# Sinkhorn in two parts: the first 14 pairs start in the drain, the last two join 14 steps later

## The chip, the cores and the metric

The kernel runs on one core of one Trainium2 chip. The metric is the device time of one execution in microseconds. Its engines are TensorE (PE; PEld are its weight loads), VectorE (DVE), ScalarE (ACT), GpSimd (POOL) and SyncE (SP), which issues the transfers. Each works through its own queue in order and waits there for semaphores.

## What is computed

The input x has 32 batches of 64 rows of 512 numbers, ctx has the same shape. A windowed cross attention with 8 heads is added to x (residual 1). Then each of the 2048 tokens, cut into 4 streams of 128, is mixed; this is the part that the change concerns:

```python
x = x + tanh(g_xattn) * xattn(layernorm(x), ctx, ...)
xn = layernorm(x);  x_norm = xn * rsqrt(mean(xn * xn) + eps)
H_res  = sinkhorn_log(x_norm @ W_res.T + base)     # 4x4 per token, 50 iterations, tau 0.1
H_pre, H_post = softmax(x_norm @ W_pre.T + ...), softmax(x_norm @ W_post.T + ...)
H_res = (1 - g) * I + g * H_res                    # g = sigmoid(gate)
y = einsum('btnc,btn->btc', xn_streams, H_pre) @ W_branch
x = x + tanh(g_ffn) * (einsum('btij,btjc->btic', H_res, xn_streams)
                       + einsum('btc,btn->btnc', y, H_post))
```

## The kernel before

The work is cut into 16 pairs of batches (128 rows each). A software pipeline over the pairs does the attention, residual 1 and the statistics, stores the normalised rows and leaves 24 logits per token in `logit`. Its last steps, with pairs 14 and 15 alone in it, are called the drain here.

Then, for all 16 pairs at once, VectorE goes through a chain of small operations (`link`, each waits for the one ahead of it): deviations (L787 to L794), logits times deviation plus base (L801, L802), the first Sinkhorn iteration in logarithms with ScalarE (L806 to L832), the gates `g_tok` (L835, L837). This is the prologue.

The other 49 iterations are the Sinkhorn loop: 98 halves, in turn over columns and rows of the 4x4 matrices `m4`. The 16 pairs lie in three streams (5, 5 and 6 pairs; 80, 80 and 96 elements per partition). In a half VectorE multiplies a stream by reciprocals (L850) and sums (L841 rows, L844 columns), ScalarE makes the next reciprocals as exp(-ln(sum)) (L1048, L1053). VectorE's order is scale 0, scale 1, sum 0, sum 1, scale 2, sum 2; ScalarE's is ln 0, ln 1, exp 0, exp 1, ln 2, exp 2.

Beside the loop TensorE and GpSimd prepare the branch y. The gates are brought from tokens to rows by 16 products with a selection matrix (`to_rows`, L586), copied by ScalarE (L1080), spread to a block-diagonal `gbd` by GpSimd (L1143); TensorE multiplies (L601, `mixed_transposed`), ScalarE copies (L1070, `copy_mixed`), TensorE multiplies with W_branch (L609, `branch_products`), ScalarE copies again (L1074, `copy_branch`), GpSimd adds the mean (L1149). ScalarE's queue holds these copies between iterations of the loop, from iteration 8 on: mixed copy n after iteration 8 + 2n, branch copy n three iterations later. TensorE's order is mixing n + 1, then branch product n. The last four pairs keep their branch product in PSUM and are multiplied near the loop's end, once 93 of the halves are done.

After the loop the coefficients `h_tok` are made for all pairs (L878, L880), brought to rows (L586 again), copied (L1087), spread by VectorE (L900) and GpSimd (L1168) in turn, multiplied with the rows (L619, `rows_mixed`), added up by VectorE (L889, L893) and stored.

A matmul of 32-bit numbers shows as two records. In the tile names of the trace the views of one tensor carry the tensor's name (`z_all` for the attention's outputs as well).

Of the kernel before, what the change touches and what calls it, by code (L numbers as in the profile page):

```python
# [74 lines left out]
K_ID, K_MASK, K_TOK, K_HEAD = 0, P, P + KW, 2 * P + KW  # L75
# [5 lines left out]
KEPT = 4  # L81
LATE = 5
COPIES = 8
UNROLL = 7
assert (ITERS - 1) % UNROLL == 0

# [48 lines left out]
def build(nc, x, ctxin, small, consts, pick_rows, w5, wl, wb, out, xn_dram):  # L135
    with ExitStack() as ctx:
# [9 lines left out]
        def sem2(name):  # L146
# [45 lines left out]
        hbd = [sb(f"hbd{b}", [P, QT, TR, NS]) for b in range(2)]  # L192
        gbd = [sb(f"gbd{b}", [P, QT, TR, NS]) for b in range(2)]
# [13 lines left out]
        o_ps = pb("o_ps", [P, 2, 512])  # L207
        a_ps = pb("a_ps", [P, 512])
        b_ps = pb("b_ps", [P, 512])
        l_ps = a_ps[:, 0:NLOG]  # L210
        sums_k, lns_k, recs = ([t[:, c * 64:c * 64 + PAIRS * NS].rearrange("p (a n) -> p a n", n=NS)
                                for t in (o_ps[:, 0], o_ps[:, 1], b_ps[:])] for c in range(3))
        def keys_ps(s):
            return o_ps[:, 0] if s.fixed and s.p == 0 else b_ps[:]

        m_ps = [s_ps[k // BANKS][:, (k % BANKS) * GT * V:(k % BANKS + 1) * GT * V].rearrange("p a k -> p (a k)")
                for k in range(NG * BANKS)]

# [20 lines left out]
        vec_b, act_b = sem("vec_b"), sem("act_b")  # L239
# [3 lines left out]
        u_mm, u_ev = sem("u_mm"), sem("u_ev")  # L243
        g_rdy, gz_mm, gz_ev, y_rdy = sem("g_rdy"), sem("gz_mm"), sem("gz_ev"), sem("y_rdy")
# [6 lines left out]
        def run_pairs(eng, program, after_first=lambda: None):  # L251
# [11 lines left out]
            for i in range(PAIRS // 2 - 2, PAIRS // 2 + 1):  # L263
                for c in range(2):
                    program(Step(i, c))

# [16 lines left out]
        cuts = [PAIRS * k // STREAMS for k in range(STREAMS + 1)]  # L283
        streams = [slice(cuts[k], cuts[k + 1]) for k in range(STREAMS)]
        whole = slice(0, PAIRS)
# [10 lines left out]
        def flat(t):  # L296
# [4 lines left out]
        h_bd = hbd + gbd  # L301
        tok_mask = consts_sb[:, K_TOK:K_TOK + P].rearrange("p (t i) -> p t i", i=NS).unsqueeze(1)\
            .broadcast_to([P, QT, TR, NS])

        def run_mix(eng, program, per=2, peeled=1):

            for i in range(peeled):
                for c in range(per):
                    program(Step(i, c, per))
            with eng.Fori(peeled, PAIRS // per) as i:  # L310
                for c in range(per):
                    program(Step(i, c, per))
# [60 lines left out]
        with nc.Block() as block:  # L373
# [270 lines left out]
            def _(v):  # L644
# [207 lines left out]
                for k in range(STREAMS):  # L852
                    sum_rows(k)
# [382 lines left out]
```

## Time and profile before

| | us |
|---|---|
| median of 3 executions | 398.61 (398.37 to 398.73) |
| profiled execution | 398.27 |
| span of the profiled execution, first to last instruction | 396.5 |
| VectorE busy | 326.3 (82%) |
| TensorE busy | 260.1 (66%) |
| ScalarE busy | 221.4 (56%) |
| GpSimd busy | 197.9 (50%) |
| mean granted TensorE clock | 0.87 of 2.4 GHz |

The profile is of one execution; its span leaves 1.77 us of the execution's time outside. A row of a timeline gives the start from the span's begin, the duration and, in brackets, how long the engine had been idle and who released it. Rows that follow each other with the same line are merged (x2).

### The profile page before, as it was taken

The page shows a single profiled execution, that of the slowest core. Times are in us where ns is not written, and L with a number is a line of the kernel's source. Part 1 is how long each engine was busy: PE and PEld are TensorE (multiplying, and loading weights), DVE is VectorE, ACT ScalarE, POOL GpSimd, SP SyncE. Part 2 cuts the span into 40 slices and gives each one's busy share as a digit, 9 for nine tenths or more (in the row PEclk, how much of TensorE's full clock was granted, in tenths as well). Part 3 has the DMA queues.
Part 4 walks back from the last instruction along what each step waited for, and adds up shares of the span by engine and source line. Part 5 has one row for each costly group of instructions (what it writes and reads, how often), then busy time and mean ns, then how long its engine had stood idle before and what let it go on. Part 6 is the DMA issues. An engine that isn't in the chain of part 4 may idle for free.

```text
span 396.5 us, 14571 instructions
## 1 busy us (share of the span) xinstructions
PE 260.1 (66%) x5216; PEld 188.2 (47%) x5216; DVE 326.3 (82%) x903; ACT 221.4 (56%) x922; POOL 197.9 (50%) x318
## 2 busy tenths in 40 slices
PE   3467788889888988898887651707455554402794
PEld 0234455455545654655555431606344454302694
DVE  6378898888988888889788547997888988999595
ACT  4355556654575457555663312776787777877200
POOL 8546487667776787678755310005444444000162
PEclk9999999999999999999999865555788886555999
DMA  5254425553544345544433018700000000000058
GB/s 194 52 141 128 132 63 154 143 152 68 146 149 142 93 131 144 144 108 117 120 100 94 28 54 224 201 2 0 0 1 2 1 0 0 1 0 2 0 164 261
DMA packets 27866, 36.20 MB, mean 91 GB/s; under 512 B 4768, under 2 KB 13216, under 8 KB 27808
## 3 DMA queue, kind: packets, MB, share of 16 engines
q1 hardware_dynamic: 27808, 35.39, 31.7%
q8 instruction: 41, 0.67, 0.8%
q14 instruction: 17, 0.14, 0.1%
HBM read 17.65 MB, written 8.39 MB: 66 GB/s over the span
## 4 chain that ended last, share of the span: by engine, by line
DVE 37%; issue 19%; POOL 17%; ACT 14%; PE 9%; POOLq 1%; DVEq 1%; DMA 1%; ACTq 0%
DVE m L850 9%; POOL q_bd L359 7%; DVE negmax L678 6%; DVE o_ps L844 5%; PE s_ps L619 4%; POOL z_all L1101 3%; DVE b_ps L844 3%; DVE prob L683 2%; DVE stats L722 2%; POOL x_res L1135 2%; ACT v_sb L971 2%; ACT prob L924 2%; DVE o_ps L841 2%; ACT z_all L1074 2%; PE b_ps L563 2%
## 5 line engine op out<-in xcount | busy, mean ns | idle before, releaser
L601 PE MATMUL a_ps<-gbd,xr_all 128*128 128x128 f32 x128 | 26.3, 371 | 47.2 <-ACT xn L1070 17.7
L700 DVE STREAM_TRANSPOSE prob_t<-prob 128x1024 f32<-128x1024 f32 x32 | 39.9, 1246 | 17.8 <-ACT prob L924 17.8
L924 ACT ACTIVATE prob<-prob 128x1024 f32<-128x1024 f32 x32 | 33.9, 1059 | 31.5 <-DVE prob L683 31.5
L359 POOL TENSOR_SCALAR q_bd<-z_all,small_sb,consts_sb 128x512 f32<-128x512 f32 x62 | 47.4, 782 | 7.1 <-ACT z_all L984 7.1
L1101 POOL TENSOR_TENSOR z_all<-o_all,rden 128x512 f32<-128x512 f32 x32 | 34.0, 1064 | 25.7 <-ACT rden L937 25.6
L601 PEld LDWEIGHTS a_ps<-gbd,xr_all 128*128 128x128 f32 x128 | 22.8, 268 | 50.3 <-POOL gbd L1143 45.0
L683 DVE TENSOR_TENSOR prob<-s_ps,negmax 128x1024 f32<-128x1024 f32 x32 | 39.2, 1225 | 5.8 <-DVE negmax L678 5.5
L850 DVE TENSOR_TENSOR m<-m,o_ps 128x80 f32<-128x80 f32 x196 | 37.1, 230 | 8.0 <-ACT o_ps L1053 7.4
L678 DVE TENSOR_REDUCE negmax<-s_ps 128x32 f32<-128x1024 f32 x32 | 38.4, 1199 | 2.9 <-PE s_ps L476 2.9
L494 PE MATMUL o_ps<-v_bd,prob_t 128*32 128x68 f32 x2048 | 37.5, 224 | 4.7 <-issue 2.4
L476 PEld LDWEIGHTS s_ps<-k_bd,q_bd 64*64 64x64 f32 x2048 | 33.5, 137 | 14.0 <-issue 14.0
L494 PEld LDWEIGHTS o_ps<-v_bd,prob_t 128*32 128x32 f32 x2048 | 32.1, 108 | 17.0 <-issue 12.3
L1048 ACT ACTIVATE o_ps<-o_ps 128x20 f32<-128x20 f32 x196 | 30.9, 179 | 14.6 <-DVE o_ps L844 9.9
L1143 POOL TENSOR_TENSOR gbd<-consts_sb,g_row 128x512 f32<-128x512 f32 x16 | 20.2, 1263 | 36.6 <-ACT g_row L1080 34.2
L476 PE MATMUL s_ps<-k_bd,q_bd 64*64 64x64 f32 x2048 | 38.0, 224 | 0.0
L563 PE MATMUL b_ps<-z_all,w_sb 128*64 128x256 f32 x256 | 33.3, 405 | 3.7 <-DVE z_all L692 3.2
L1149 POOL TENSOR_TENSOR z_all<-z_all,g_row 128x512 f32<-128x512 f32 x12 | 12.6, 1048 | 35.0 <-ACT z_all L1074 35.0
L469 PE MATMUL s_ps<-mask_bf,ident_bf 128*128 128x512 bf16 x64 | 19.8, 391 | 12.8 <-POOL q_bd L359 12.8
L1053 ACT ACTIVATE o_ps<-o_ps 128x20 f32<-128x20 f32 x196 | 27.4, 170 | 0.0
L944 ACT ACTIVATE k_bd<-b_ps,bk_head,consts_sb 128x512 f32<-128x512 f32 x30 | 21.7, 774 | 6.6 <-PE b_ps L548 6.6
L609 PE MATMUL s_ps<-wb_sb,xr_t 128*128 128x128 f32 x64 | 12.2, 359 | 19.9 <-issue 19.9
L1168 POOL TENSOR_TENSOR hbd<-consts_sb,h_row 128x512 f32<-128x512 f32 x4 | 4.9, 1235 | 40.1 <-ACT h_row L1087 37.7
(141 smaller groups left out, 697.1 us busy)
## 6 DMA issues: line engine op xcount, KB each, us to landing
v_bd<-v_t SPq DMA_DIRECT2D x64, 72.2 KB, 2.2
x_in<-x SPq DMA_DIRECT2D x16, 256.0 KB, 3.1
ctx_in<-ctx SPq DMA_DIRECT2D x16, 256.0 KB, 3.4
x_res<-x SPq DMA_DIRECT2D x16, 256.0 KB, 3.8
xn_scratch<-xn SPq DMA_DIRECT2D x16, 256.0 KB, 3.0
out<-z_all SPq DMA_DIRECT2D x16, 256.0 KB, 2.8
v_bd<-v_t SPq DMA_DIRECT2D x64, 36.1 KB, 2.3
v_bd<-v_t SPq DMA_DIRECT2D x64, 34.0 KB, 2.0
```

Source lines behind the costliest of these rows:

```text
L359: ins = eng.tensor_scalar(q_bd[s.b][:, :, k, :], q_sb[s.b].rearrange("p (a t) -> p a t", t=TB), small_sb[:, C_BQ:C_BQ + 1], side_mask[:, k ...
L476: mm = pe.matmul(s_ps[n.g][halves[b ^ j], (j * GT + e) * V:(j * GT + e + 1) * V, :], q_bd[s.b][halves[b], tb].rearrange("p u t -> p (u t)" ...
L494: mm = pe.matmul(o_ps[c:c + 32, e // (GT // 2), at:at + QD * HW].rearrange("p (a w) -> p a w", w=HW), prob_t[n.b][:, j, e, h].rearrange("p ...
L563: mm = pe.matmul(b_ps[halves[b]].rearrange("p (e j t) -> p j e t", j=BANKS, t=TB)[:, x], w5_sb[:, 3 + x, u * C:(u + 1) * C], o_c[m1.b].rea ...
L601: mm = pe.matmul(a_ps[:, c], row(xr_all, s)[:, c], gbd[s.b][:, t].rearrange("p a i -> p (a i)"), start=True, stop=True)
L678: v.tensor_reduce(negmax[n.b][:], s_ps[n.g][:], AX.X, ALU.max, negate=True).then_inc(mx, 1)
L683: v.tensor_tensor(prob[n.b][:], s_ps[n.g][:], negmax[n.b][:].unsqueeze(2) .broadcast_to([P, BANKS * GT * V, KW]), ALU.add).then_inc(sub, 1)
L700: v.transpose(prob_t[n.b][:].rearrange("p j e h u t -> p (j e h u t)"), prob[n.b][:].rearrange("p a k -> p (a k)")).then_inc(tr, 1)
L844: v.tensor_reduce(sums_k[k][:, streams[k]], cols(m4, streams[k]), AX.X, ALU.add).then_inc(red[k], 1)
L850: v.tensor_tensor(m4[:, g], m4[:, g], over(recs[k], g), ALU.mult).then_inc(mul[k], 1)
L924: a.activation(prob[n.b][:], prob[n.b][:], ACT.Exp, scale=SCALE).then_inc(ex, 1)
L1101: pool.tensor_tensor(o_t[m.step.b][:, m.g].rearrange("p (e w) -> p e w", w=U * HD), o_all[m.b][:].rearrange("p e a w -> p (e a) w")[:, :, ...
```

## The change

The pairs are cut in two parts, `parts = [0:14, 14:16]`, and the streams are now 7, 7 and 2 pairs.

- Prologue and drain: the prologue of part 0 runs on VectorE in the drain, with the last turned output, residual, statistics and normalisation of pairs 14 and 15 between its links. ScalarE's queue of the drain is written out the same way.
- Loop: streams 0 and 1 start alone. Between their first 14 halves VectorE goes through the prologue of part 1, one half at each `pause`. From half 14 on each main half n is followed by half n - 14 of stream 2. All loops over halves are unrolled. When the main streams have finished, stream 2 has 14 halves left. Four of them go first; the others alternate with the outputs of the finished pairs.
- Gates and coefficients to rows: per part; gates go through `b_ps`, coefficients in products over 32 rows into four banks, with the diagonal written by GpSimd into `logit` and multiplied ahead of time.
- Mixing and output products: in two halves of 64 rows (`HR` = 16 tokens), `gbd` and `hbd` are half as wide. Three pairs (`KEPT`) instead of four keep their branch product in PSUM.
- The copies on ScalarE: gate rows of part 0 after half 3, of part 1 after iteration 4 of the joint loop; branch copy n one iteration after mixed copy n.
- Loads of the normalised rows: three of four are issued in the drain.

```diff
-KEPT = 4
+MAIN = PAIRS - 2
+EARLY = 14
+KEPT = 3
+PLAIN = MAIN - KEPT
...
-        cuts = [PAIRS * k // STREAMS for k in range(STREAMS + 1)]
-        streams = [slice(cuts[k], cuts[k + 1]) for k in range(STREAMS)]
+        parts = [slice(0, MAIN), slice(MAIN, PAIRS)]
+        streams = [slice(0, MAIN // 2), slice(MAIN // 2, MAIN), parts[1]]
...
+                def gates_to_rows(g):
+                    n, a = NG1, parts[g].stop - parts[g].start
+                    pe.wait_ge(vec_b[g], VB["g"])
+                    for t in range(QT):
+                        for j in range(NS):
+                            c0 = t * P + NS - 1 - j
+                            mm = pe.matmul(b_ps[:, t * a * n:(t + 1) * a * n].rearrange("p (a k) -> p a k", k=n),
+                                           pick_sb[:, c0:c0 + P], g_tok[:, parts[g], j, :], start=(j == 0), stop=(j == NS - 1))
+                    mm.then_inc(g_mv, 1)
+
+                def rows_of_tokens(g, src, first):
+                    for j in range(NS):
+                        for t in range(QT):
+                            r, c0 = slice(t * TR, (t + 1) * TR), t * P + NS - 1 - j
+                            mm = pe.matmul(h_ps[:, t, parts[g]], pick_sb[r, c0:c0 + P], src[r, parts[g], j, :],
+                                           start=first and j == 0, stop=not first and j == NS - 1, skip_group_check=True)
+                    return mm
...
                     for t in range(QT):
-                        c = slice(t * P, (t + 1) * P)
-                        mm = pe.matmul(a_ps[:, c], row(xr_all, s)[:, c], gbd[s.b][:, t].rearrange("p a i -> p (a i)"),
-                                       start=True, stop=True)
+                        for e in range(2):
+                            mm = pe.matmul(banks[:, 2 + e, t * C:(t + 1) * C], row(xr_all, s)[halves[e], t * DIM:(t + 1) * DIM],
+                                           gbd[n % 2][halves[e], t].rearrange("p a i -> p (a i)"), start=True, stop=True)
...
+                gates_to_rows(0)
+                pe.wait_ge(g_row_rdy, 1)
+                for n in range(MAIN):
                     mixed_transposed(n)
-                    if 0 < n <= PAIRS - KEPT:
+                    if 0 < n <= PLAIN:
                         if n > 2:
                             pe.wait_ge(gz_ev, n - 2)
                         branch_products(n - 1, m_ps[(n - 1) % 2], False)
+                    if n == 2:
+                        pe.wait_ge(u_ev, n + 1)
+                        gates_to_rows(1)
+                        pe.wait_ge(g_row_rdy, 2)
...
+                coefficients_to_rows(0)
+                pe.wait_ge(h_row_rdy, 2)
+                for n in range(MAIN, PAIRS):
+                    mixed_transposed(n)
+                for p in range(MAIN):
+                    rows_mixed(p)
+                for n in range(MAIN, PAIRS):
+                    pe.wait_ge(out_rdy, n - KEPT + 1)
+                    branch_products(n, m_ps[n % KEPT], True)
+                pe.wait_ge(u_ev, PAIRS)
+                coefficients_to_rows(1)
+                for p in range(MAIN, PAIRS):
+                    rows_mixed(p)
...
+                early_half()
+                early_half()
+                deviations(1, early_half)
+                early_half()
+                early_half()
+                prologue(1, early_half)
...
+                sum_rows(2)
+                for n in range(EARLY, HALVES):
+                    main_half(n)
+                    last_half(n - EARLY)
...
+                coefficients(0)
+                for n in range(HALVES - EARLY, HALVES - EARLY + 4):
+                    last_half(n)
                 v.wait_ge(h_row_rdy, 1)
+                v.wait_ge(gz_mm, MAIN)
+                spread(0)
+                last_half(HALVES - EARLY + 4)
+                for n in range(HALVES - EARLY + 5, HALVES):
+                    last_half(n)
+                    rows_out(n - (HALVES - EARLY + 5))
...
-                    n, odd = divmod(it - COPIES, 2)
-                    if not odd and 0 <= n < PAIRS:
-                        copy_mixed(n)
-                    if odd and 0 <= n - 1 < PAIRS - KEPT:
-                        copy_branch(n - 1)
+                for n in range(EARLY, HALVES):
+                    main_half(n)
+                    last_half(n - EARLY)
+                    it, second = divmod(n - EARLY, 2)
+                    if second and it == 4:
+                        copy_gates(1)
+                    if second and it % 2 == 0 and it // 2 < PLAIN:
+                        copy_branch(it // 2)
+                    if second and it % 2 == 1 and it // 2 + 1 < PLAIN:
+                        copy_mixed(it // 2 + 1)
+                    if second and 0 <= it - (2 * PLAIN - 1) < KEPT:
+                        copy_mixed(it - (PLAIN - 1))
```

ScalarE's queue in the loop. Before, from the second mixed copy (L1070) to the branch copy of the pair ahead of it (L1074); L1048 and L1053 are logarithm and reciprocal, `o_ps` streams 0 and 1, `b_ps` stream 2:

```order
L1070 COPY xr_t<-a_ps 128x512
L1048 ACTIVATE o_ps<-o_ps 128x20 x2
L1053 ACTIVATE o_ps<-o_ps 128x20 x2
L1048 ACTIVATE b_ps<-b_ps 128x24
L1053 ACTIVATE b_ps<-b_ps 128x24
L1048 ACTIVATE o_ps<-o_ps 128x20 x2
L1053 ACTIVATE o_ps<-o_ps 128x20 x2
L1048 ACTIVATE b_ps<-b_ps 128x24
L1053 ACTIVATE b_ps<-b_ps 128x24
L1074 COPY z_all<-s_ps 128x512
```

After, from the third mixed copy (L1215) over one iteration (L1194, L1199; `s_ps` is stream 2) to the gate rows of part 1 (L1225) and the branch copy of the third pair itself (L1220):

```order
L1215 COPY xn<-banks 128x2x4x64
L1194 ACTIVATE banks<-banks 128x28 x2
L1199 ACTIVATE banks<-banks 128x28 x2
L1194 ACTIVATE s_ps<-s_ps 128x8
L1199 ACTIVATE s_ps<-s_ps 128x8
L1194 ACTIVATE banks<-banks 128x28 x2
L1199 ACTIVATE banks<-banks 128x28 x2
L1194 ACTIVATE s_ps<-s_ps 128x8
L1199 ACTIVATE s_ps<-s_ps 128x8
L1225 COPY g_row<-banks 128x4x10
L1220 COPY z_all<-s_ps 128x512
```

What moved: a branch copy stands one iteration behind the mixed copy of its own pair, where three lay between, and the second gate-row copy stands ahead of one of them.

TensorE's queue from the first gate rows on. Before (L586 gate rows, L601 mixing, L609 branch product):

```order
L586 MATMUL a_ps<-g_tok,pick_sb 128x80 x16
L601 MATMUL a_ps<-gbd,xr_all 128x128 x8
L609 MATMUL s_ps<-wb_sb,xr_t 128x128 x4
L601 MATMUL a_ps<-gbd,xr_all 128x128 x4
L609 MATMUL s_ps<-wb_sb,xr_t 128x128 x4
L601 MATMUL a_ps<-gbd,xr_all 128x128 x4
L609 MATMUL s_ps<-wb_sb,xn 128x128 x4
```

After (L592 gate rows, L621 mixing, L629 branch product):

```order
L592 MATMUL banks<-g_tok,pick_sb 128x70 x16
L621 MATMUL banks<-gbd,xr_all 128x64 x16
L629 MATMUL s_ps<-wb_sb,xr_t 128x128 x4
L621 MATMUL banks<-gbd,xr_all 128x64 x8
L629 MATMUL s_ps<-wb_sb,xr_t 128x128 x4
L592 MATMUL banks<-g_tok,pick_sb 128x10 x16
L621 MATMUL banks<-gbd,xr_all 128x64 x8
L629 MATMUL s_ps<-wb_sb,xn 128x128 x4
```

What moved: a second block of 16 gate products, 10 columns wide, stands between branch product 1 and mixing 3, and a mixing is eight products of 64 rows instead of four of 128.

## Rows read from the trace of the kernel before

**Rows 1.** Windows: us; busy us (x) of PE, PEld, DVE, ACT, POOL; granted clock, DMA share, GB/s.
```profile
223.00:248.70 25.70, 9.65 (x107) 6.84 (x106) 14.92 (x46) 6.02 (x22) 3.80 (x9) 0.67 0.40 117
248.70:370.00 121.30, 54.05 (x288) 50.57 (x288) 109.96 (x591) 93.87 (x617) 32.23 (x28) 0.66 0.05 15
370.00:396.50 26.50, 18.34 (x160) 18.02 (x160) 17.25 (x27) 0.37 (x1) 10.39 (x8) 0.98 0.53 159
248.80:255.90 7.10, 7.08 (x32) 6.87 (x32) 6.77 (x38) 5.46 (x39) 0.00 (x0) 0.50 0.87 240
```

**Rows 2.** VectorE's timeline in the drain; in brackets idle time and its releaser.
```profile
224.75 0.18 DVE L725 BATCH_NORM_AGGREGATE mv<-stats 128x2 f32<-128x6 f32 x1
226.84 0.71 DVE L692 STREAM_TRANSPOSE z_all<-z_all 128x512 f32<-128x512 f32 x1 [1.90 <-POOL z_all L1101]
230.88 0.75 DVE L713 SCALAR_TENSOR_TENSOR x<-b_ps,gains,x_res 128x512 f32<-128x512 f32 x1 [3.33 <-PE b_ps L563]
...
248.68 0.39 DVE L841 TENSOR_REDUCE o_ps<-m 128x20 f32<-128x80 f32 x2
```

**Rows 3.** Timeline of two undisturbed halves; start, duration, engine, line.
```profile
355.56 0.38 DVE L850 TENSOR_TENSOR m<-m,o_ps 128x80 f32<-128x80 f32 x2
...
357.21 0.37 ACT L1048 ACTIVATE o_ps<-o_ps 128x20 f32<-128x20 f32 x2
...
357.49 0.29 ACT L1053 ACTIVATE o_ps<-o_ps 128x20 f32<-128x20 f32 x2
...
357.79 0.23 DVE L850 TENSOR_TENSOR m<-m,o_ps 128x80 f32<-128x80 f32 x1
```

**Rows 4.** Groups by shape, 262 to 370 us: count, busy us, mean ns, idle before.
```profile
L850 DVE TENSOR_TENSOR m<-m,o_ps 128x80 f32<-128x80 f32 x174 | 32.9, 231 | 7.7 <-ACT o_ps L1053 7.2 <-issue 0.5
...
L850 DVE TENSOR_TENSOR m<-m,b_ps 128x96 f32<-128x96 f32 x87 | 21.2, 243 | 0.0
L844 DVE TENSOR_REDUCE o_ps<-m 128x20 f32<-128x80 f32 x86 | 21.1, 290 | 0.0
...
L841 DVE TENSOR_REDUCE o_ps<-m 128x20 f32<-128x80 f32 x88 | 16.7, 235 | 0.0
...
L844 DVE TENSOR_REDUCE b_ps<-m 128x24 f32<-128x96 f32 x44 | 14.5, 329 | 1.5
...
L841 DVE TENSOR_REDUCE b_ps<-m 128x24 f32<-128x96 f32 x44 | 11.5, 261 | 1.5
...
L1070 ACT COPY xr_t<-a_ps 128x512 f32<-128x512 f32 x8 | 4.7, 591 | 1.2 <-PE a_ps L601 1.2
```

**Rows 5.** TensorE's timeline, gate rows.
```profile
248.79 7.09 PE L586 MATMUL a_ps<-g_tok,pick_sb 128*128 128x80 f32 x32 [8.77 <-DVE g_tok L837]
```

**Rows 6.** TensorE's timeline in the loop: mixing (L601) and branch products (L609).
```profile
296.82 2.05 PE L601 MATMUL a_ps<-gbd,xr_all 128*128 128x128 f32 x8 [3.07 <-ACT xr_t L1070]
298.66 1.67 PE L609 MATMUL s_ps<-wb_sb,xr_t 128*128 128x128 f32 x8
301.91 1.13 PE L601 MATMUL a_ps<-gbd,xr_all 128*128 128x128 f32 x8 [1.58 <-ACT xn L1070]
302.88 1.06 PE L609 MATMUL s_ps<-wb_sb,xn 128*128 128x128 f32 x8
```

**Rows 7.** Timeline after the loop.
```profile
370.81 3.79 PE L586 MATMUL b_ps<-h_tok,pick_sb 128*128 128x64 f32 x32 [0.84 <-DVE h_tok L880]
...
375.10 1.58 DVE L900 TENSOR_TENSOR hbd<-consts_sb,h_row 128x512 f32<-128x512 f32 x1 [4.34 <-ACT h_row L1087]
```

**Rows 8.** Chain of work that ended last, after the loop: start, microseconds, what.
```profile
376.74 14.57 PE s_ps L619 x128
391.33 0.69 DVE z_all L893
```

**Rows 9.** TensorE's timeline: two 64-row products that write one bank (b_ps).
```profile
8.91 1.11 PE L540 MATMUL b_ps<-ctx_in,w_sb 64*64 64x512 f32 x1 [0.91 <-DVE xn L346]
8.91 1.11 PE L541 MATMUL b_ps<-ctx_in,w_sb 64*64 64x512 f32 x1
```

More of the change, by code:

```diff
@@ L73 @@
 NSMALL = C_BASE + NLOG
[L75 removed]
+K_ID, K_MASK, K_TOK, K_HEAD = 0, P, P + KW, P + KW + C
 K_SIDE = K_HEAD + V
@@ L262, in run_pairs @@
                     program(Step(i, c))
-            for i in range(PAIRS // 2 - 2, PAIRS // 2 + 1):
+            for i in range(PAIRS // 2 - 2, PAIRS // 2 + (drain is None)):
                 for c in range(2):
                     program(Step(i, c))
+            if drain is not None:
+                drain()
         def row(t, s):
@@ L840, in sum_rows @@
+                run_pairs(v, pair, clear, drain)
                 def sum_rows(k):
@@ L908, in _ @@
+                v.wait_ge(h_row_rdy, 3)
+                spread(MAIN)
+                for p in range(MAIN, PAIRS):
+                    rows_out(p)
             @block.scalar
@@ new lines, in lifted, with drain @@
+                def lifted(g):
+                    after(g, "col_ln")
+                    answer(g, a.activation(m4[:, parts[g]], m4[:, parts[g]], ACT.Exp, bias=LN_LIFT))
+                def drain():
+                    m2, m1 = Step(PAIRS // 2 - 1, 0), Step(PAIRS // 2 - 1, 1)
+                    variances(0)
+                    outputs(Group(m1, NG - 1))
+                    residual_deviation(m2)
+                    squares(0)
+                    shifted(0)
+                    residual_deviation(m1)
+                    row_logs(0)
+                    rows(m2)
+                    col_exponentials(0)
+                    logits(m2)
+                    col_logs(0)
+                    rows(m1)
+                    lifted(0)
@@ L1045, in logs @@
+                run_pairs(a, pair, gates_of_small, drain)
                 def logs(k, n):
@@ new lines, in _ @@
+                logits(Step(PAIRS // 2 - 1, 1))
+                main_half(2)
+                main_half(3)
+                squares(1)
+                copy_gates(0)
+                for n in range(4, 8):
+                    main_half(n)
+                shifted(1)
+                main_half(8)
+                row_logs(1)
+                main_half(9)
+                col_exponentials(1)
+                main_half(10)
+                main_half(11)
+                col_logs(1)
+                copy_mixed(0)
```

581 lines of the change are left out of this document (327 added, 254 removed).

## Prediction

> **What bounds the kernel now.** I read the windows first [rows 1]. The last 173.5 of the 396.5 us are 25.7 of the attention's drain and the Sinkhorn prologue, 121.3 the Sinkhorn loop and 26.5 the mixing and the stores. In the loop VectorE is busy 110 of 121.3 us, so the loop is VectorE's; in the last 26.5 us no engine is busy more than 70%, and in the drain none more than 58%. The drain is a chain of short waits: VectorE waits 3.33 us for the last output projection, then works alone [rows 2]. The loop shows as a period [rows 3]: one step ("half") is two scales, two sums, a third scale, a third sum. Two halves take 357.79 - 355.56 = 2.23 us, and VectorE is full: two 80-element scales of 0.23 us take 0.38 in a row, so the second starts 0.15 later. ScalarE's answer (two logarithms from 357.21, two exponentials from 357.49 to 357.78) is there just as VectorE wants it. The mixing of the end starts after all 98 halves [rows 7, 8].
>
> **What changes, part by part.**
>
> A. *The start.* The main 14 pairs no longer wait for pairs 14 and 15. Their first prologue step can go at 224.95 (statistics of pair 14 are done). I walk VectorE's new queue with the old durations: five links of 0.21 us to 226.0; the last turned output waits for GpSimd as now, 226.84 to 227.5 [rows 2]; five links to 228.6; ScalarE's answer 0.6; four links to 230.05; three logit operations 1.5; three more 1.0; residual and statistics of pair 15, now inside, 1.8 (to 234.3); row sums 0.45, ScalarE 0.45, three operations 1.4 (236.6); normalisation of pair 15 1.6 (238.2); the last nine operations 2.8. The first sum starts at **241.0 instead of 248.68: 7.7 us gained**. Bounds 6 to 9.
>
> B. *The period.* Main streams are now 7 + 7 pairs (112 elements) and the late one 2 pairs. Elements and instructions per half are the same, so VectorE's own bound stays 1.12 us. But the two big streams go in step, and less work (the two-pair stream) stands between their sums and their next scales. From 80 to 96 elements a scale grows 12 ns, a row sum 26, a column sum 39 [rows 4]; carried on to 112: 0.26, 0.28, 0.36 us. Column half: scales start at 0 and 0.18, sums at 0.36 and 0.615, the second ends at 0.96; ScalarE's second logarithm starts 0.03 later, the first exponential 0.09 behind that and takes 0.17, and VectorE goes 0.04 later: 1.29 us. Row half the same way: 1.15. Two halves: **2.44 us instead of 2.23**. Bounds: 2.24 (VectorE's) and 2.50. Loop: 49 x 2.44 = 119.6, plus 0.8 until the first scale: 241.0 + 120.4 = 361.4.
>
> C. *Copies and links in the loop.* A 0.59 us copy on ScalarE [rows 4] costs the old loop 0.3 us; now it stands in a gap that ScalarE has anyway (free at 0.33, wanted at 0.67, the logarithm behind it can start 0.48 after the copy does): 0.1 each, 25 of them, 2.5 us. The 32 links of the late prologue (0.21 us each) go into VectorE's gap of 0.42 per half, in bunches of 5, 5, 4, 3, 3, 1, 3, 2, 1, 3, 2: 2.6 us stick out. Sum: 366.5. (The old loop had 28 copies and six loop ends on top of 98 x 1.12: 11.5 us of its 121.3.)
>
> D. *First gate rows.* ScalarE's queue has the copy of the gate rows after only four halves; it was after sixteen. It needs TensorE's 16 products (32 records), and TensorE first waits for the logits of pair 15, which ScalarE copies after half 1: 243.3. The same block took 7.09 us [rows 5], at half clock (granted 0.50, 1.2 of 2.4 GHz) [rows 1]; ready 250.5, copied 250.9, next scale 251.3. Without it half 4 starts at 247.9. **3.4 us** in which the whole loop stands. At full clock (the same count in 3.79 us [rows 7]) nothing.
>
> E. *Copies one step apart.* This decides. After the copy of mixed rows m TensorE does the mixing of m+1, then the branch product of m, and ScalarE waits for that product in its own queue, ahead of every logarithm of the loop. Before, three iterations lay between the two copies (7.5 us), now one. From the end of the first copy to the second's turn there are 2.44 + 0.10 - 0.59 = 1.95 us. TensorE needs for the pair of groups 3.5 us when it starts at half clock (296.82 to 300.33) and 2.0 at full clock (301.91 to 303.94) [rows 6]. The mixing is now 16 records in two 64-row halves instead of 8; I take them as side by side, so the same time (two projections of 64 rows run over the same 1.11 us [rows 9]). Which clock? TensorE is now idle, from the product to the next copy's end, for 3.3 us (second copy, two halves, first copy). In rows 6 the group of 296.82 follows 3.07 us of idling and starts slow, the one after 1.58 is fast; of the eight groups between 281 and 343 us like the first, with 2.5 us or more of idling ahead, seven started slow. So 3.5. The cycle is 3.5 + 0.2 + 3.13 (copy, two halves, copy) = 6.83 instead of 5.07: 1.76 us, for nine of the ten pairs: **15.8 us**. At full clock 0.3 each, 2.6.
>
> F. *Second gate rows.* Between copies 2 and their product TensorE gets another 16 products (10 columns wide), ScalarE waits for them, copies, and waits again for mixing 3 and product 2. The 80-column block took 7.09 us for 32 records, 222 ns each at half clock, while 32 records of 64 columns took 118 ns at full clock [rows 5, 7]: twice the clock, half the time, whatever the width. So 7.1, plus 0.4 for copy and wake-ups, plus E's 1.8: **9.3 us**; at full clock 4.3.
> By the Trainium skill, page "TensorEngine Tiling (Array Packing)", Performance Considerations (Instruction Overhead), a matmul has some 60 cycles of overhead, so that one column costs as much as 60. By that alone the 32 records would take an estimated 1.6 us at half clock and F would be 3.8, D nothing. The rows here say that it is not the columns streamed that set the time.
>
> Loop end: 366.5 + 3.4 + 15.8 + 9.3 = **395.0**, against 370.0.
>
> G. *The tail.* Before: 26.5 us [rows 1], of it 3.79 for the coefficient rows [rows 7], 14.57 for 16 pairs on TensorE (0.9 each) and some 4.5 from the last sum at 392.0 to the end [rows 8]. Now the late stream has 14 halves left, and alone each takes 0.87 (a scale, a sum, two ScalarE answers in a row). Four go first (3.5), then the coefficients of pair 0 (0.7; with GpSimd beside it a spread of twice the elements took 1.58 [rows 7]), two halves (1.3), ScalarE's answer and its copy of mixed rows 14, for which TensorE stands in front of mixing 15 (1.0), mixing 15 (1.1) and the first pair's rows (1.0): first output at 8.6. Nine steps of half and output at 0.93 end at 17.1, the next five outputs are paced by TensorE (2.5), two branch products 1.8, the last coefficient rows 1.8 (32-row tiles taken four side by side), their copy and the spread 1.0, two pairs 1.8, output 0.7, store and end 3.2. That is **30**, and 26.5 were there. Bounds 27 and 40 (TensorE at half clock through the first outputs: 34; tiles not side by side: 40).
>
> Sum: 395.0 + 30 = 425.0 us of span. The profiled execution took 398.27 with a span of 396.5, and lies 0.34 under the median: **427**.
>
> **Rivals.**
> 1. *The clock stays up* (E, F and D at full clock where they can be): 427 - 13.2 - 5.0 = 409. For: the old loop had every second group at full clock. Against: the idling of 3.3 us that E itself makes.
> 2. *Narrow products are cheap, and the change is faster.* If the price goes by the columns streamed (10, 64 or 70 in place of 128), product pairs take under the 1.95 us of E, D is nothing, F some 2 us, and with a period between the bounds of B (2.34) the loop ends at 366.5 - 4.9 + 2 = 363.6; with a tail of 29 the time is 394.4, 1% under 398.6. It decides at 1.75 us for mixing plus branch product. Against: 64, 80 and 128 columns go at 118 ns (full), 222 (half) and 250 ns (half, 8 in 2.05 with the last one's run-out) a record, one rate per clock, in rows 5 to 7.
> 3. *The halves of the array do not go side by side.* Then a mixing takes 16 x 222 ns, E is 3.6 us each (+16), F +2, each output pair 1.8 instead of 0.9 (+11) and the coefficient rows +8: 464. For it one thing speaks: both halves of a pair now write the same PSUM bank. Against: the projections of rows 9 do so too, and lie side by side.
> By the Trainium skill, same page, Restrictions and Gotchas (PSUM Pressure), different row tiles can't use one PSUM bank at the same time. By that rule rival 3 would hold for the output pairs alone, some 438. The trace has two 64-row products in one bank over the same 1.11 us, so I give it little.
> 4. *The late stream isn't hidden*: it is in G already; if nothing had to wait in E and F, the tail would still be no shorter than before, 400.
>
> **Chances.** Forecast 0.45 (its own range 416 to 440), rival 1 or something between 0.30, rival 3 in part or whole 0.08, rival 2 0.08, something near rival 4 (396 to 404) 0.09. The range 401 to 446 leaves out rival 2, half of the last and most of rival 3. A measurement here tells 0.2% (0.8 us) from no change. Faster 0.09, same 0.02, slower 0.89.
>
> **What would show it.** The first main sum near 241 (A); two undisturbed halves near 2.44 us (B); a ScalarE idle time of 3 us before the first gate-row copy (D), of about 7 before the second and 1.8 before nine copies of branch products (E, F), all ended by TensorE; TensorE's groups at half clock; loop end near 395; last outputs 30 us later. Wrong would be: no idle time of ScalarE before those copies, product pairs under 1.95 us, or a period at 2.24.

## The result and the profile after

| | before | after |
|---|---|---|
| median of the runs beside each other, us | 398.63 (398.37 to 398.73, 4 runs) | 435.83 (435.25 to 436.66, 4 runs) |
| ratio, 95% interval | | 1.0936 (1.0917 to 1.0955) |
| profiled execution, us | 398.27 | 435.25 |
| its span, us | 396.5 | 433.4 |
| first sum of the main streams, us from the start | 248.68 | 242.06 |
| main streams done (coefficients of VectorE), us | 370 | 401.13 |
| from there to the end, us | 26.5 | 32.3 |

The forecast was 427.0, with a range of 401 to 446. The windows of the changed kernel, cut at the same places as [rows 1] (busy time and count of TensorE, its weight loads, VectorE, ScalarE and GpSimd; granted clock; DMA share; GB/s):

```profile
223.00:242.06 19.06, 9.31 (x103) 6.61 (x102) 14.06 (x44) 5.47 (x21) 3.81 (x9) 0.72 0.53 152
242.06:401.10 159.04, 69.66 (x407) 64.42 (x408) 117.25 (x593) 88.44 (x598) 23.85 (x31) 0.51 0.03 8
401.10:433.40 32.30, 26.32 (x432) 25.24 (x432) 16.39 (x48) 6.04 (x33) 9.02 (x14) 0.83 0.44 131
```

The middle line has most of the story: the start gains 6.6 us, the loop loses 37.7, the tail loses 5.8. The loop is 159.0 us instead of 121.3, VectorE is busy 117 of them instead of 110: it works little more and stands 42 us instead of 11. And TensorE's granted clock is 0.51, the lower of its two levels (1.2 of 2.4 GHz) in practice all through, where it was 0.66. Who makes VectorE stand is in the list of waits (total us, times, longest):

```profile
DVE m L934 <- ACT banks L1199: 36.4, 19, 9.5
...
ACT z_all L1220 <- PE s_ps L629: 23.2, 10, 4.1
```

and in ScalarE's groups of the stretch from 250 to 400 us (count, busy us, mean ns, idle time ahead and its releaser):

```profile
L1220 ACT COPY z_all<-s_ps 128x512 f32<-128x512 f32 x11 | 6.4, 586 | 23.2 <-PE s_ps L629 23.2
L1215 ACT COPY xr_t<-banks 128x512 f32<-128x512 f32 x8 | 4.7, 589 | 0.2
...
L1225 ACT COPY g_row<-banks 128x280 f32<-128x280 f32 x1 | 0.4, 393 | 3.3 <-PE banks L592 3.3
...
L1225 ACT COPY g_row<-banks 128x40 f32<-128x40 f32 x1 | 0.2, 192 | 5.1 <-PE banks L592 5.1
```

VectorE waits for ScalarE's reciprocals, and these stand behind copies that wait for TensorE: the branch copy (L1220) 23.2 us in ten waits (nine of 2.12 and one of 4.06), the two copies of gate rows (L1225) 3.3 and 5.1. The sum, 31.6, is 85% of the 37.2 us lost. The mixed copy (L1215), twin of the branch copy in size, waits 0.2.

One cycle of the branch copies, first on ScalarE's timeline, then on TensorE's:

```profile
292.69 0.59 ACT L1215 COPY xn<-banks 128x512 f32<-128x512 f32 x1
297.43 0.58 ACT L1220 COPY z_all<-s_ps 128x512 f32<-128x512 f32 x1 [2.12 <-PE s_ps L629]
299.95 0.59 ACT L1215 COPY xr_t<-banks 128x512 f32<-128x512 f32 x1
304.70 0.58 ACT L1220 COPY z_all<-s_ps 128x512 f32<-128x512 f32 x1 [2.12 <-PE s_ps L629]
```
```profile
293.42 1.97 PE L621 MATMUL banks<-gbd,xr_all 64*128 64x64 f32 x16 [3.29 <-ACT xn L1215]
295.32 2.07 PE L629 MATMUL s_ps<-wb_sb,xn 128*128 128x128 f32 x8
300.69 1.97 PE L621 MATMUL banks<-gbd,xr_all 64*128 64x64 f32 x16 [3.29 <-ACT xr_t L1215]
```

The mixed copy ends at 293.28, TensorE does mixing and branch product until 297.39, ScalarE takes its copy at 297.43, 2.12 us after it could have. The cycle is 304.70 - 297.43 = 7.27 us. The circle is closed: TensorE waits 3.29 us for ScalarE's copy, ScalarE 2.12 us for TensorE's product, VectorE for both. The sixteen 64-row records take 1.97 us, what eight whole ones take at this clock (2.05 in [rows 6]): the halves of the rows lie side by side.

The gate rows, on the timelines of ScalarE, VectorE (the middle row) and TensorE:

```profile
251.54 0.39 ACT L1225 COPY g_row<-banks 128x280 f32<-128x280 f32 x1 [3.33 <-PE banks L592]
```
```profile
252.26 0.45 DVE L934 TENSOR_TENSOR m<-m,banks 128x112 f32<-128x112 f32 x2 [3.67 <-ACT banks L1199]
```
```profile
278.88 7.00 PE L592 MATMUL banks<-g_tok,pick_sb 128*128 128x10 f32 x32 [3.20 <-ACT xn L1215]
```

The last row is the second block: 32 records with 10 columns in 7.00 us, where 80 columns took 7.09 [rows 5].

Late in the loop, with no copy left, the period can be read from the scales of the two main streams (two halves apart), then the coefficients and the first output; behind it the tail on TensorE:

```profile
385.69 0.45 DVE L934 TENSOR_TENSOR m<-m,banks 128x112 f32<-128x112 f32 x2
...
388.14 0.45 DVE L934 TENSOR_TENSOR m<-m,banks 128x112 f32<-128x112 f32 x2
...
401.13 0.40 DVE L978 TENSOR_SCALAR h_tok<-m,gains 128x224 f32<-128x224 f32 x1
...
411.39 0.69 DVE L993 TENSOR_TENSOR z_all<-s_ps,g_row 128x512 f32<-128x512 f32 x1 [4.96 <-PE s_ps L644]
```
```profile
404.54 1.97 PE L621 MATMUL banks<-gbd,xr_all 64*128 64x64 f32 x16 [0.77 <-ACT h_row L1266]
407.48 1.97 PE L621 MATMUL banks<-gbd,xr_all 64*128 64x64 f32 x16 [0.97 <-ACT xn L1215]
409.38 13.94 PE L644 MATMUL s_ps<-xr_all,hbd 64*64 64x128 f32 x224
423.24 2.05 PE L629 MATMUL s_ps<-wb_sb,xn 128*128 128x128 f32 x16
```

Two halves take 2.45 us against 2.23 [rows 3]. The first output comes 10.3 us after the loop (411.39), 2.0 of them for the mixed rows of the first pair (409.38 to 411.39, at granted clock 0.50). The 14 main pairs take 13.94 on TensorE, 0.87 a pair once the clock is up.

### The profile page after: what moved, and what is told of

Same layout as the page of the kernel before. It is cut to its first block, busy times and chain, and to the rows that moved or that the text cites. A ratio compares the mean times of both kernels' runs of the same rounds, so it can differ in the third digit from the quotient of the medians.

```text
span 433.4 us, 15117 instructions
## 1 busy us (share of the span) xinstructions
PE 283.7 (65%) x5600; PEld 209.4 (48%) x5600; DVE 331.9 (77%) x926; ACT 220.9 (51%) x934; POOL 187.4 (43%) x327
## 4 chain that ended last, share of the span: by engine, by line
DVE 32%; PE 21%; issue 16%; POOL 15%; ACT 12%; POOLq 1%; DMA 1%; DVEq 1%; ACTq 0%
DVE m L934 7%; POOL q_bd L357 7%; PE banks L621 6%; DVE negmax L723 5%; PE s_ps L629 5%; DVE banks L928 4%; PE s_ps L644 4%; PE banks L592 3%; POOL z_all L1288 3%; DVE prob L728 2%; DVE stats L764 2%; POOL x_res L1322 2%; ACT v_sb L1099 2%; DVE banks L925 2%; ACT prob L1030 2%
## 5 line engine op out<-in xcount | busy, mean ns | idle before, releaser
L934 DVE TENSOR_TENSOR m<-m,banks 128x112 f32<-128x112 f32 x196 | 44.3, 267 | 38.2 <-ACT banks L1199 36.4
L621 PE MATMUL banks<-gbd,xr_all 64*128 64x64 f32 x256 | 31.5, 422 | 46.9 <-ACT xr_t L1215 26.8
L621 PEld LDWEIGHTS banks<-gbd,xr_all 64*128 64x128 f32 x256 | 28.9, 324 | 50.5 <-issue 47.6
L1194 ACT ACTIVATE banks<-banks 128x28 f32<-128x28 f32 x196 | 32.9, 182 | 35.0 <-DVE banks L928 22.8
L498 PE MATMUL banks<-v_bd,prob_t 128*32 128x68 f32 x2048 | 37.6, 224 | 4.3 <-issue 2.3
L498 PEld LDWEIGHTS banks<-v_bd,prob_t 128*32 128x32 f32 x2048 | 32.1, 108 | 16.7 <-issue 10.8
L629 PE MATMUL s_ps<-wb_sb,xn 128*128 128x128 f32 x64 | 14.5, 401 | 38.0 <-issue 38.0
L567 PE MATMUL banks<-z_all,w_sb 128*64 128x256 f32 x256 | 33.6, 408 | 4.1 <-DVE z_all L737 3.5
L629 PEld LDWEIGHTS s_ps<-wb_sb,xn 128*128 128x128 f32 x64 | 12.5, 293 | 38.9 <-issue 38.2
L928 DVE TENSOR_REDUCE banks<-m 128x28 f32<-128x112 f32 x98 | 29.5, 346 | 0.0
L1199 ACT ACTIVATE banks<-banks 128x28 f32<-128x28 f32 x196 | 28.4, 176 | 0.0
L473 PE MATMUL s_ps<-mask_bf,ident_bf 128*128 128x512 bf16 x64 | 19.8, 391 | 12.9 <-POOL q_bd L357 12.9
```

Of the source, the lines that this page charges most:

```text
L498: mm = pe.matmul(o_ps[c:c + 32, e // (GT // 2), at:at + QD * HW].rearrange("p (a w) -> p a w", w=HW), prob_t[n.b][:, j, e, h].rearrange("p ...
L621: mm = pe.matmul(banks[:, 2 + e, t * C:(t + 1) * C], row(xr_all, s)[halves[e], t * DIM:(t + 1) * DIM], gbd[n % 2][halves[e], t].rearrange( ...
L629: mm = pe.matmul(dst[:, t * DIM:(t + 1) * DIM], mix_t[n % 4][:, t * P:(t + 1) * P], wb_sb[:], start=not keep or t == 0, stop=not keep, ski ...
L928: v.tensor_reduce(sums_k[k][:, streams[k]], cols(m4, streams[k]), AX.X, ALU.add).then_inc(red[k], 1)
L934: v.tensor_tensor(m4[:, g], m4[:, g], (over_i if n % 2 else over_j)(recs[k], g), ALU.mult)\
```

## The experiments

Theory: three copies of ScalarE, each put closer to the TensorE block that feeds it than that block takes at half clock, hold the loop; the rest is the tail and the period. Every kernel was timed beside the kernel before on its chip, whose median was 398.55 to 399.31 us there and 398.63 beside the changed kernel; a difference between kernels from different chips can be off by as much, 0.8 us. "After" is 435.83. "Joint loop" are the iterations in which stream 2, the late stream, runs along; mixed copies are L1215 and branch copies L1220, and where an edit adds or removes lines these numbers move by a few (L1219 in experiment 4, L1218 and L1223 in 7).

**1. Branch copies one iteration later.** Everything else is the changed kernel.

```diff
-if second and it % 2 == 0 and it // 2 < PLAIN:
-    copy_branch(it // 2)
+if second and it % 2 == 0 and 0 <= it // 2 - 1 < PLAIN:
+    copy_branch(it // 2 - 1)
```

> Theory: ScalarE's wait for the branch product, one iteration behind the mixed copy, stops the loop. Here each branch copy comes three iterations behind the mixed copy of its pair (as in the kernel before), nothing else changes. Ten waits of 2.12 us and the one of 4.06 go, with the wake-up some 2.2 and 4.1 each: 26 us less, 435.8 - 26 = 410. The wait of 5.07 us for the second gate rows stays. Rival (the waits only move, to the mixed copies or to TensorE): 430 or more, with idle time of ScalarE ahead of L1215. Rival 2 (the period of two halves is what costs): the same time, 436.

Measured: 413.08 us (412.44 to 413.53), ratio 1.0353 (1.0335 to 1.0370): 22.8 less. ScalarE waits for no branch product any more. I had expected 410, from ten waits of 2.12 us and wake-ups on top of them; the list of waits has 23.2 in all. TensorE is as slow as before:

```profile
302.85 1.97 PE L621 MATMUL banks<-gbd,xr_all 64*128 64x64 f32 x16 [1.10 <-ACT xn L1215]
304.75 2.07 PE L629 MATMUL s_ps<-wb_sb,xn 128*128 128x128 f32 x8
307.91 1.97 PE L621 MATMUL banks<-gbd,xr_all 64*128 64x64 f32 x16 [1.09 <-ACT xn L1215]
```

The cycle is 5.06 us instead of 7.27 with the same 3.97 us of products. So it is the distance in the queue, not the product's length by itself, that costs. This one move gives back 61% of the loss.

**2. and 3. The gate rows.** In experiment 2 the second block and its copy go behind the loop's mixings (the copy from iteration 4 of the joint loop to iteration 30); in 3 the first copy goes behind main half 6 instead of 3.

```diff
-if second and it == 4:
+if second and it == 30:
     copy_gates(1)
```
```diff
 squares(1)
-copy_gates(0)
-for n in range(4, 8):
+for n in range(4, 7):
     main_half(n)
+copy_gates(0)
+main_half(7)
```

> The second block of gate products stands behind mixing 13 in TensorE's queue and its copy after iteration 30. Theory: ScalarE's wait of 5.07 us goes, and the 4.06 ahead of the third branch copy becomes 2.12 like its neighbours: 7 us less with the copy, 428.6. Rival (the loop gets the wait back at the end, since the block now runs later): no change, or part of it as idle time at iteration 30.

> The copy of the first gate rows stands after half 6 instead of half 3 in ScalarE's queue. Theory: the 3.33 us of ScalarE's idle time before it go, and the first mixing still is in time for its copy after half 11: 3.4 us less, 432.4. Rival: the first mixed copy becomes late instead and the time stays at 435.8.

Measured: 429.92 (429.01 to 430.04) and 432.31 (432.14 to 433.07), that is 5.9 and 3.5 less. In each the wait that it aims at is gone. The second gate block stood in a cycle of 14.46 us (copies of branch products at 275.71 and 290.17) instead of 7.27: 7.2 us by itself. Of them 6.6 show at the loop's end (394.55 against 401.13) and 5.9 in the time; where the rest went was not followed up. The coefficients of experiment 2:

```profile
394.55 0.40 DVE L977 TENSOR_SCALAR h_tok<-m,gains 128x224 f32<-128x224 f32 x1
```

**4. The clock.** Behind each branch product but the first, TensorE does six products more into a bank that nobody reads at that time.

```diff
 branch_products(n - 1, m_ps[(n - 1) % 2], False)
+if n > 1:
+    for t in range(6):
+        pe.matmul(m_ps[2][...], mix_t[(n - 1) % 4][...], wb_sb[:], start=True, stop=True)
```

> TensorE does six products more (into a bank that is free then, result not used) behind each branch product from the second on, 12 records in the 3.3 us in which it is idle. Theory (TensorE's pair of groups takes 4.0 us only because the clock is at half, and the clock is at half because of the idle time): the granted clock rises, the pair takes 2.0 to 2.5 us, the waits of 2.12 shrink to 0.2 to 0.6 for nine pairs: 14 to 18 us less, 418 to 422. Rival (the pair takes 4.0 us for the form of its products, 64 rows by 64 columns in two halves, whatever the clock): the groups keep their length and the time stays at 436. Rival 2: clock stays at half in spite of the work.

Measured: 424.75 (423.21 to 428.45, 5 runs), ratio 1.0617 (1.0596 to 1.0638): 11.1 less with more work on the engine that is waited for, though less than the 14 to 18 expected. The timeline, of an execution that took 428.45, shows why:

```profile
306.68 1.11 PE L621 MATMUL banks<-gbd,xr_all 64*128 64x64 f32 x16 [1.47 <-ACT xr_t L1219]
307.72 2.08 PE L629 MATMUL s_ps<-wb_sb,xr_t 128*128 128x128 f32 x8
...
319.20 1.11 PE L621 MATMUL banks<-gbd,xr_all 64*128 64x64 f32 x16 [0.94 <-ACT xn L1219]
320.24 1.16 PE L629 MATMUL s_ps<-wb_sb,xn 128*128 128x128 f32 x8
```

Only some groups run at full clock (2.2 us for the pair at 319.20), and several are caught half way, the mixing fast and the branch product slow. From 290 to 357 us the granted clock is 0.73 instead of 0.50; the waits of the branch copies sum to 15.7 us instead of 23.2. So the clock is a cause beside the distance. That at full clock all through the waits would nearly go is an estimate, not shown: the pair of 2.2 us against the 1.95 between the two copies would leave some 0.3 each.

**5. The same distance in the kernel before.** No halves of the array, no late stream.

```diff
-if odd and 0 <= n - 1 < PAIRS - KEPT:
-    copy_branch(n - 1)
+if odd and 0 <= n < PAIRS - KEPT:
+    copy_branch(n)
```

> The kernel before, with one edit: the branch copy of pair n is queued on ScalarE one iteration behind the mixed copy of pair n instead of three. It has three undisturbed streams, full width products, the old start and the old tail. Theory (the distance of the two copies is the cause of the waits, not the 64-row halves and not the late stream): between the first copy's end and the second's turn lie about 2.0 us, TensorE's pair of groups takes 3.5 to 4.0 us at half clock, so ScalarE waits 1.5 to 2.1 us ahead of most of the 12 branch copies, and the time is 414 to 424 us; if the clock stays up through some of the groups, fewer wait and the time is 405 to 414. Rival (the waits come from the 64-row halves of the changed kernel, or from its late stream): no waits here, 398 to 400.

Measured: 419.7 (418.57 to 420.76), ratio 1.0516 (1.0469 to 1.0563), 20.6 us more than the kernel beside it. All twelve branch copies wait, 20.3 us in all, the longest 1.82:

```profile
301.67 0.58 ACT L1074 COPY z_all<-s_ps 128x512 f32<-128x512 f32 x1 [1.68 <-PE s_ps L609]
```
```profile
298.10 2.05 PE L601 MATMUL a_ps<-gbd,xr_all 128*128 128x128 f32 x8 [3.32 <-ACT xr_t L1070]
299.94 1.69 PE L609 MATMUL s_ps<-wb_sb,xr_t 128*128 128x128 f32 x8
```

One line of the queue makes more than half of the whole loss in the kernel before. The pair of groups takes 3.53 us here and 3.97 in the changed kernel, behind the same idle time of 3.3 us: the clock rises within the branch product here and does not there. That was the open point behind the term that I had sized wrongly, and experiment 6 takes it up.

**6. The mixing over the whole array.**

```diff
-for t in range(QT):
+for t in range(0, QT, 2):
     for e in range(2):
-        pe.matmul(banks[:, 2 + e, t * C:(t + 1) * C], x[halves[e], t * DIM:(t + 1) * DIM], gbd[n % 2][halves[e], t])
+        pe.matmul(banks[:, 2 + e, t * C:(t + 2) * C], x[:, t * DIM:(t + 1) * DIM], gbd[n % 2][:, t:t + 2])
```

> The changed kernel, but each mixing is issued as four products over all 128 rows with 128 columns, the shape that the kernel before has, instead of eight over 64 rows with 64 columns. The sums then run over both halves of the rows, so the mixed rows are other numbers; the queues, waits, copies and the count of everything else are the changed kernel's. In the changed kernel the pair of groups takes 3.97 us, at granted clock 0.50 to its end, behind 3.29 us of idling; in the kernel before with the branch copies close it takes 3.5, the clock rises within the branch product, behind 3.32 us of idling. Theory (it is the form of the mixing on the array, half of the rows at a time, that keeps the clock from rising): the pair takes 3.5 us here too, ScalarE waits 1.65 instead of 2.12, nine times, and the clock is up more often later: 428 to 432.5 us against 435.8. Rival (the clock stays down for another reason, such as what ran before the loop): 435 to 436.5, waits of 2.12.

The mixed rows are other numbers here, so this kernel serves for its time alone.

Measured: 431.47 (430.99 to 432.09, 5 runs), ratio 1.0798 (1.0780 to 1.0817): 4.4 less. The same waits, queues and copies, and the mixing itself is no faster:

```profile
300.15 2.04 PE L621 MATMUL banks<-gbd,xr_all 128*128 128x128 f32 x8 [3.29 <-ACT xr_t L1215]
301.99 1.91 PE L629 MATMUL s_ps<-wb_sb,xr_t 128*128 128x128 f32 x8
```

The branch product, which the edit doesn't touch, ends its 8 records in 1.91 instead of 2.07; the pair takes 3.75, the granted clock from 290 to 357 us is 0.58 instead of 0.50, the branch copies wait 19.8 us in all instead of 23.2. So the form of the mixing bears on the clock that the product behind it gets. But the pair was expected at 3.5, as in experiment 5, and half of the difference stays: what else holds the clock down in the changed kernel is open.

**7. All three moves together, and the order of the streams.** First the three moves of experiments 1 to 3; then, with them, another order in the joint loop, the late stream between the main ones; then that order alone in the changed kernel.

```diff
 for n in range(EARLY, HALVES):
-    main_half(n)
-    last_half(n - EARLY)
+    scale(0, n)
+    scale(2, n - EARLY)
+    sum_other(0, n)
+    scale(1, n)
+    sum_other(2, n - EARLY)
+    sum_other(1, n)
```

> The changed kernel with all three moves of copies at once: branch copies one iteration later, the first gate rows behind main half 6, the second gate rows behind the loop. Theory (the three waits are separate): 435.8 - 22.8 - 5.9 - 3.5 = 403.6 plus up to 2, since the second gate wait and the branch waits overlap: 402 to 406 us, with no wait of ScalarE for TensorE over 0.5 us left in the loop. Rival (one bottleneck stands behind another, so that the gains don't add): 408 us or more.

> The former kernel, and in the joint loop another order: VectorE scale main 0, scale late, sum main 0, scale main 1, sum late, sum main 1, and ScalarE's logarithms and exponentials in the order main 0, late, main 1. Theory (the period of 2.45 us is ScalarE's answer to the two main streams that go in step; VectorE's own work is 2.24): with the late stream between the main ones two halves take 2.24 to 2.32 us, 42 iterations gain 42 x 0.13 to 0.21 = 5 to 9 us: 395 to 399 us. Rival (the period is bound by VectorE's own work on the wider tiles): no gain, 402 to 406.

> The changed kernel with the other order of streams alone, all copies where the change has them. If the period's loss counts beside the waits for TensorE: the undisturbed halves gain, the iterations with waits gain nothing (there ScalarE's wait sets the cycle): 428 to 432 us. If the waits hide it all: 435 to 436; if the period isn't set by the order: 435 to 437 or worse.

Measured: 403.24 (402.93 to 404.42), 400.16 (399.59 to 401.19, 12 runs) and 433.33 (432.65 to 433.61). The gains of the moves add: 22.8 + 5.9 + 3.5 = 32.2, and 32.6 came. No wait for TensorE is left in the loop, and what remains against before is a tail that is 6.4 us longer less a loop that ends 1.6 earlier. The new order gains 3.1 and 2.5, under what I expected of both (5 to 9, and 4 to 8). In the undisturbed halves it does what it should: the same scale starts at 345.01 and 347.28, two halves in 2.27 us instead of 2.45. But in an iteration with a copy both orders take the same, which I put down to VectorE having no gap left in which the copy could hide (first the two scales, then two copies of one iteration on ScalarE):

```profile
345.01 0.27 DVE L933 TENSOR_TENSOR m<-m,banks 128x112 f32<-128x112 f32 x1
...
347.28 0.27 DVE L933 TENSOR_TENSOR m<-m,banks 128x112 f32<-128x112 f32 x1
```
```profile
292.55 0.59 ACT L1218 COPY xn<-banks 128x512 f32<-128x512 f32 x1
295.09 0.59 ACT L1223 COPY z_all<-s_ps 128x512 f32<-128x512 f32 x1
```

2.54 us an iteration here, 2.53 in the old order (copies at 292.76 and 295.29). A copy costs 0.27 us in the full loop and 0.09 in the one with a gap.

**8. The tail, and a kernel that beats both.** In the changed kernel, mixing 15 goes behind the mixed rows of the first two pairs. In the fastest changed kernel so far (400.16), mixings 14 and 15 go into the loop, more late halves ahead of the first output (eight instead of six by the edit; the expectation says three more), and the last coefficient rows ahead of the last two main pairs. Then, on top, the last products of the loop three halves later.

```diff
+gates_to_rows(1); mixed_transposed(MAIN)
 for c in range(KEPT):
     branch_products(PLAIN + c, m_ps[c], True)
+mixed_transposed(MAIN + 1)
 coefficients_to_rows(0)
-for n in range(MAIN, PAIRS):
-    mixed_transposed(n)
 for p in range(MAIN):
+    if p == MAIN - 2:
+        coefficients_to_rows(1)
     rows_mixed(p)
```

> The changed kernel with mixing 15 behind the mixed rows of the first two pairs in TensorE's queue instead of ahead of all. In the changed kernel the first output comes 10.3 us after the loop's end, 1.97 us of it for mixing 15 at half clock. If that chain of TensorE sets the tail: the first outputs 2 us earlier, TensorE then does the same work in another order and the clock rises no sooner, the end gains 0 to 1 us: 434.8 to 435.8 us. If the first output alone sets the tail: 433.8.

> The kernel with late copies and the new order of streams, and its tail in another order: mixings 14 and 15 and their copies inside the loop (iterations 34 and 40), three more late halves ahead of the first output, and the coefficient rows of pairs 14 and 15 ahead of the last two main pairs in TensorE's queue. Theory (the tail is TensorE's queue: 2.2 us of coefficient rows, two mixings of 1.97 with ScalarE's copies between them, 14 pairs at 0.87, then branch products, coefficient rows and two pairs with two waits between): the first mixed rows start 4 us earlier, and the waits of 0.8 and 0.2 at the end go: 394 to 397 us against 400.2. Rival (the late stream's 14 halves set the end): they end about 2 us earlier at most, 398 to 400.

> The kernel with the tail's new order, and its last work of TensorE inside the loop (the three kept branch products and mixing 15) three main halves later, so that it ends just ahead of the coefficient rows instead of 4.2 us ahead. There the 64 records of the coefficient rows took 3.9 us at half clock, in the kernel with the late copies 2.2 at full clock. Theory (the idle 4.2 us is what let the clock fall): the coefficient rows take 2.2 us, all behind them comes up to 1.7 us earlier, the copy of mixed rows 15 costs up to 0.5: 394.2 to 395.2 us against 396.1. Rival (the clock falls anyway, or the copy of mixed rows 15 holds the rows back as long): 395.8 to 397.

Measured: 435.62 (435.48 to 435.80), no difference; 396.11 (395.52 to 397.07), ratio to before 0.9926 (0.9898 to 0.9953); 394.79 (394.07 to 396.26), ratio 0.9903 (0.9877 to 0.9928). In the first of them the first output came 8.1 us behind the loop instead of 10.3, but TensorE's clock was lower in two places of its profiled execution:

```profile
401.45 1.97 PE L601 MATMUL banks<-logit,pick_sb 32*128 32x56 f32 x32 [2.20 <-DVE m L935]
403.17 1.96 PE L601 MATMUL banks<-h_tok,pick_sb 32*128 32x56 f32 x32
...
427.70 2.85 PE L644 MATMUL s_ps<-xr_all,hbd 64*64 64x128 f32 x32 [0.77 <-DVE hbd L984]
```

The coefficient rows took 3.68 us instead of 2.67 and the last two pairs 2.85 instead of 1.96, 1.9 us more. So the time doesn't tell what the order alone is worth: an earlier first output may be worth nothing, or the clock may have taken it back. The other two beat before by 0.7% and 1.0%; the two are not told apart by their intervals. The timeline of the second, then of the third (an execution of 396.08, near the top of its range):

```profile
366.29 1.97 PE L601 MATMUL banks<-logit,pick_sb 32*128 32x56 f32 x32 [4.22 <-DVE m L932]
368.01 1.96 PE L601 MATMUL banks<-h_tok,pick_sb 32*128 32x56 f32 x32
```

```profile
366.37 1.11 PE L601 MATMUL banks<-logit,pick_sb 32*128 32x56 f32 x32 [0.69 <-ACT xn L1218]
367.30 1.40 PE L601 MATMUL banks<-h_tok,pick_sb 32*128 32x56 f32 x32
370.27 12.85 PE L644 MATMUL s_ps<-xr_all,hbd 64*64 64x128 f32 x192 [1.57 <-DVE hbd L985]
```

Kept busy to the end of the loop, TensorE does the coefficient rows in 2.33 us; idle 4.22 us ahead of them it took 3.68. More than half of the 1.35 us is given back at once: TensorE waits 1.57 us instead of 0.76 for the first output product, as ScalarE's copy of the rows stands behind the fourth late half and starts at 369.04 only. The profiled executions of the two kernels are as long as each other (span 394.3); what makes the median of the third lower isn't shown.

## Why the prediction came out as it did

The sign, the mechanism and its place held; the time was 8.8 us (2%) under the measured one. Point by point:

- **A, the start.** Forecast 241.0, measured 242.06. The queue started 0.4 us ahead of the forecast (224.56) and went as walked; one answer of ScalarE kept VectorE idle for 0.66 us (at 235.99) where I had put 0.45, and the rest of what it is late is spread over the steps. It gains 6.6 instead of 7.7.
- **B, the period.** 2.44 forecast, 2.45 measured. That it is the order of the streams, not the wider tiles, is experiment 7: 2.27 with the late stream between the main ones.
- **C, copies in the gap.** 0.1 us each forecast, 0.09 measured where nothing waits. The 2.6 us of the late prologue were not measured apart.
- **D, first gate rows.** 3.4 forecast; ScalarE waited 3.33, VectorE 3.67, and the move of the copy alone brought 3.5.
- **E, copies one step apart.** The mechanism held, and the term was mis-sized. The step that failed is "so 3.5": from [rows 6] I took a pair that starts at half clock and is caught up by a rising clock in its branch product (1.67 us). It took 3.97, the clock never rose, the cycle was 7.27 instead of 6.83: 2.20 us nine times, 19.8 instead of 15.8. I had taken the 64-row mixing as equal to the whole one; it is in its own time, but not in what the clock does behind it. Experiment 6 shows that for half of the difference (3.97 to 3.75); why the other half came is open. I had the other end of the clock as a rival and not this one.
- **F, second gate rows.** 9.3 forecast with E's part in it; measured 14.46 for the cycle against 5.07, 9.4. Priced by columns (rival 2) they would have been some 2.
- **G, the tail.** 30 forecast, 32.3 measured. 1.7 of the 2.3 lie ahead of the first output: mixing 15 took 1.97 at half clock where I took 1.1, and the first pair's rows 2.0 where I took 1.0. Mixing 14 ran at half clock too (1.97), but ScalarE's copy of it didn't have to wait.
- **The sum.** 1.1 (A) + 4.0 (E) + 2.3 (G) make 7.4 of the 8.4 us by which the span of 425.0 was short; the last 1.0 lies in the rest of the loop.
- **Rivals.** 1 (the clock stays up) fell, though experiment 4 shows that it is worth 11 us when only part of it is brought about. 2 (narrow products are cheap) fell: 10 columns took 7.00 us. By the Trainium skill, page "TensorEngine Tiling (Array Packing)", Performance Considerations (Instruction Overhead), the 32 records would have taken an estimated 1.6; the trace does not agree, with 7.00, more than four times as long. 3 (halves not side by side) fell: 16 records of 64 rows in 1.97 us, an output pair in 0.87. By the Trainium skill, the same page, Restrictions and Gotchas (PSUM Pressure), different row tiles can't use one PSUM bank at the same time; the output pairs would then not have gone side by side, and the time would have been some 438. The trace does not agree: the two halves of a pair write one bank (other partitions of it) and take 0.87 us a pair, no more than the whole-row pairs before ([rows 8], 14.57 for 16). 4 (the late stream isn't hidden) is what remains once the three copies are moved: 403.2 in experiment 7, for the reason given there.

## What to carry to other kernels

Where an engine's queue holds a copy of another engine's product, price the time from that product's last input to the copy's turn, at the slow clock, and with every product that stands between; a copy that has one step of slack less than that stops everything behind it, every time around. When work is spread to fill a loop, the copies that serve it must keep their distance: moving three copies of ScalarE's queue, and the gate block that one of them waits for, turned a loss of 37 us into one of 4; another order of the streams and of the tail made it a gain of 1%. And an engine that waits for another leaves it idle in turn. Work put into that idle time brought part of the clock back, and 11 us (experiment 4); short idle times alone did not (experiment 1).

## What the runs showed of the hardware

- Behind the same idle time of 3.3 us, a branch product (8 records, 128 columns, all rows) took 2.07 us behind a mixing in 64-row halves, 1.91 behind a mixing over all rows in the same kernel (experiment 6), and 1.69 in the kernel before with its branch copies close (experiment 5). With idle times of only 1.1 us, in experiment 1, the granted clock still was 0.50 from 290 to 357 us. In the kernel before it was 0.78 from 290 to 345. I had looked at idle time alone.
- More work can make TensorE answer sooner: with six products more a cycle, the pair fell from 3.97 to 2.2 us at best, and the kernel by 11 us (experiment 4).
- A record of 32-bit products costs the same with 10 moving columns as with 80: 219 and 222 ns at half clock.
- Row halves of 64, four times 32 rows, or whole rows: at one clock the time goes by the count of whole-array passes. Sixteen 64-row records took 1.97 us, eight whole ones 2.05 at half clock; 32 records of 32 rows took 1.97, too (366.29 in experiment 8), and 1.11 at full clock.
